# Four smear layers: the stretch between two layers rebuilt

## What was changed

The hardware loop over the layers becomes a Python loop, so each layer's instructions stand in the program once. In a layer's last channel the sum of the eighth product and the second part of the tail are added by PE (16 matmuls into one bank) and DVE, in place of GpSimd. The group sums of five of six channel pairs are formed ahead; PE adds the sixth, and the statistics' other parts come after the sum. Mean, variance and channel totals have PSUM columns of their own (MEAN, VAR, the ends of QT's banks). Step 0's mask work (all but its products) moves into the boundary's code, between the operations of the norm. For a layer's first two nodes, rows are spread on PE (wide, spread_first) and copied by ScalarE (lay_first) in place of the way through DRAM. zinv has four buffers, and look-ahead past the last block is left out. even_signal and next_signal, called below, are fetch_sig's copies, ordered so that all of the even channel's come first.

```diff
+        MEAN = WR[:, 3 * 512 - P + 2:3 * 512 - P + 2 + G]
+        VAR = WR[:, 3 * 512 - P + 2 + G:3 * 512 - P + 2 + 2 * G]
...
+            def lay_first(l, j):
+
+                eng.wait_ge(z_spun, 2 * l + j + 1)
+                wait(eng, prod_ready, past(l * C * N))
+                eng.activation(zspread[:, 0, j, :, :], IS[:, 0:2 * HALF].rearrange("p (r t) -> p r t", r=2),
+                               ACT.Copy).then_inc(z_laid, 1)
+
+            def begin_layer(l):
+                done, first = l * 4, l * C * N
+                take_squares(first + AHEAD, AHEAD)
                 eng.wait_ge(var_psum, l + 1)
-                eng.activation(rstd[:, :], IS[:, G:2 * G], ACT.Ln, bias=gneps[:, 0:1], scale=1.0 / (N * C * GE)).then_inc(act_done, 1)
+                eng.activation(rstd[:, :], VAR, ACT.Ln, bias=gneps[:, 0:1], scale=1.0 / (N * C * GE)).then_inc(act_done, 1)
                 eng.wait_ge(act_done, done + 1)
                 eng.activation(rstd[:, :], rstd[:, :], ACT.Exp, scale=-0.5).then_inc(rstd_ready, 1)
                 fetch_x(l * FETCHES, 512)
+                exponentials(first + 3, 3)
 
...
-                fetch_sig(l * FETCHES, l * C, 0, 0)
-                fetch_sig(l * FETCHES, l * C, 1, 512)
-
+                wait(eng, Yt_ready, past(l * C))
+                for part in range(2):
+                    even_signal(l * FETCHES, part)
+                for part in range(2):
+                    next_signal(part)
+                log_magnitude(first + 4, 4)
+                lay_first(l, 0)
+                inverse_root(first + 4, 4)
+                lay_first(l, 1)
...
+                if c == 0 and j == 0:
+                    return
...
+            def spread_first(l):
+
+                for j in range(2):
+                    eng.wait_ge(z_wide, 2 * l + j + 1)
+                    if j == 1:
+                        eng.wait_ge(z_laid, 2 * l + 1)
+                    for r in range(2):
+                        for k, n in ((0, P), (1, REST)):
+                            a = r * HALF + k * P
+                            for rows in HALVES:
+                                last = eng.matmul(IS[rows, a:a + n], wide[0:n, j, k, r * BI:(r + 1) * BI], cst[0:n, 0:n],
+                                                  start=True, stop=True)
+                    last.then_inc(z_spun, 1)
...
+                    if c == 0 and j == 0:
+                        spread_first(it // C)
+                        return
...
+                if last and j == N - 1:
+                    wait(eng, Et_re_ready, re_done(min(t + 2, TILES)))
+                    eng.wait_ge(Et_ready, past(t + 1))
+                    products_tm_piece(j, 1, HALF - TMP).then_inc(tm_psum, 1)
+                    return
...
+            def end_layer(l):
+
+                it = (l + 1) * C
+                eng.wait_ge(Et_ready, past(min(it * N + 1, TILES)))
+                second_smear(it).then_inc(t1_psum, 1)
+                eng.wait_ge(acc_done, past(adds(it)))
+                eng.wait_ge(prod_ready, past(it * N))
+                terms = [(of, v, to) for of in (acc[:, 0, :, :], prod[:, :, :])
+                         for v, to in enumerate((ident, con("turned", ALLP)))]
+                for k, n in ((0, P), (1, REST)):
+                    for i, (of, v, to) in enumerate(terms):
+                        last = eng.matmul(IS[0:n, 512 + k * P:512 + (k + 1) * P], of[:, v, k * P:k * P + n], to,
+                                          start=(i == 0), stop=(i == 3))
+                last.then_inc(last_psum, 1)
+                finish_y(it, 0)
+                if l < LAYERS - 1:
+                    transpose_weights(it * N + 1, 1)
+                    transpose_raw(it * N + 1, 1, 0).then_inc(wr_ready, 1)
...
+            def begin_layer(l):
+                first = l * C * N
+                together = con("samebatch", ALLP)
+                eng.wait_ge(Et_ready, past(first + 1))
+                eng.wait_ge(gsum_ready, l + 1)
+                eng.matmul(MEAN, together, part[:, 0, :], start=True, stop=False)
+                eng.matmul(MEAN, together, gsum[:, PAIRS - 1, :], start=False, stop=True).then_inc(mean_psum, 1)
+                eng.wait_ge(x_final, past(l * C))
+                transpose_raw(first + 1, 1, 1).then_inc(im_ready, 1)
+                eng.wait_ge(vtot_ready, l + 1)
+                eng.matmul(VAR, together, part[:, 1, :], start=True, stop=False)
+                eng.matmul(VAR, together, m2[:, PAIRS - 1, :], start=False, stop=False)
+                eng.matmul(VAR, cst[LOW, COLS["samebatch"][0]:COLS["samebatch"][0] + P], dev2[LOW, PAIRS - 1, :],
+                           start=False, stop=False)
+                eng.matmul(VAR, together, gtot[:, :], start=False, stop=True).then_inc(var_psum, 1)
+                transpose_squares(first + 4, 4)
+                eng.wait_ge(im_taken, l + 1)
+                fetch_x(l * FETCHES, 512)
+                eng.wait_ge(dchot_ready, l + 1)
+                one = dc[:, :, :].rearrange("p h a -> p (h a)")
+                eng.matmul(QT[:, 0, S:S + CP * N], together, dchot[:, :, :], start=True, stop=True)
+                eng.matmul(QT[:, 0, S + CP * N:S + CP * N + CP], con("rows2", ALLP), one, start=True, stop=True)
+                eng.matmul(QT[:, 1, S:S + CP * N], con("batchof", ALLP), dchot[:, :, :], start=True, stop=True)
+                for u in range(TMH):
+                    last = eng.matmul(QT[:, 2, S + u * CP:S + (u + 1) * CP], con(f"nodeof{u}", ALLP), one, start=True, stop=True)
+                last.then_inc(nb_psum, 1)
+                fetch_sig(l * FETCHES, 0, 0)
+                fetch_sig(l * FETCHES, 1, 512)
+                transpose_weights(first + 2, 2)
+                transpose_raw(first + 2, 2, 0).then_inc(wr_ready, 1)
+                eng.wait_ge(sig_taken, 2 * (l * FETCHES + 1))
...
+                if it % C > 0:
+                    eng.tensor_tensor(Yt[:, :, :], tail[:, :, 0, :], IS[:, 2 * P:4 * P].rearrange("p (k q) -> p k q", k=2),
+                                      ALU.add).then_inc(u_ready, 1)
+                else:
+                    eng.tensor_tensor(tail[:, :, 0, :], tail[:, :, 0, :], tail[:, :, 1, :], ALU.add).then_inc(tail_added, 1)
+                    eng.wait_ge(tail_added, it // C)
+                    eng.wait_ge(last_psum, it // C)
+                    eng.sem_inc(dve_gate, 1)
+                    eng.tensor_tensor(Yt[:, :, :], tail[:, :, 0, :], IS[:, 512:512 + 2 * P].rearrange("p (k q) -> p k q", k=2),
+                                      ALU.add).then_inc(Yt_ready, 1)
 
...
+            def partial_sums():
+                then(eng.tensor_reduce(part[:, 0, :], gsum[:, 0:PAIRS - 1, :].rearrange("p c g -> p g c"), AX.X, ALU.add))
+                then(eng.tensor_reduce(part[:, 1, :], m2[:, 0:PAIRS - 1, :].rearrange("p c g -> p g c"), AX.X, ALU.add))
+
...
+            def begin_layer(l):
+                first = l * C * N
+                eng.wait_ge(mean_psum, l + 1)
+                then(eng.tensor_scalar(mean[:, :], MEAN, 1.0 / (N * C * GE), None, ALU.mult))
                 then(eng.scalar_tensor_tensor(gtmp[:, :, :], mean[:, :].unsqueeze(1).to_broadcast([P, PAIRS, G]), -float(GE),
                                               gsum[:, :, :], ALU.mult, ALU.add))
                 then(eng.scalar_tensor_tensor(dev2, gtmp[:, :, :], 1.0 / GE, gtmp[:, :, :], ALU.mult, ALU.mult))
-                then(eng.tensor_tensor(dev2, dev2, m2[:, :, :], ALU.add))
-                then(eng.memset(dev2[HALVES[1], PAIRS - 1, :], 0.0))
-                eng.tensor_reduce(gtot[:, :], dev2.rearrange("p c g -> p g c"), AX.X, ALU.add).then_inc(vtot_ready, 1)
+                eng.tensor_reduce(gtot[:, :], dev2[:, 0:PAIRS - 1, :].rearrange("p c g -> p g c"), AX.X, ALU.add).then_inc(vtot_ready, 1)
+
+                mask_transposed_im(first + 1, 1, im_taken)
+                magnitudes(first + 3, 3, (2,))
+                eng.tensor_copy(lcol[:, 0:2], pcol[:, 1:3, l])
+                eng.tensor_copy(lcol[:, 2:3], pcol[:, 4:5, l])
+                eng.tensor_copy(lrow[:, 0:2, :], prow[:, 1:3, l, :])
+                then(eng.tensor_copy(lrow[:, 2:3, :], prow[:, 3:4, l, :]))
+
                 eng.wait_ge(rstd_ready, l + 1)
                 normalise(l * FETCHES, 0)
...
+                mask_natural(first + 1, 1, l * C * 2 * TMH)
+                mask_transposed_re(first + 1, 1, Et_ready)
...
+                eng.wait_ge(sig_even_ready, l * FETCHES + 1)
+                for j in range(2):
+                    v = sigs[0].rearrange("p k (q i) -> p k q i", i=N)[:, 0:2, B:3 * B, j]
+                    eng.tensor_tensor(wide[:, j, :, :].rearrange("p k (q i) -> p k q i", i=N),
+                                      v.unsqueeze(3).to_broadcast([P, 2, 2 * B, N]),
+                                      zinv[:, j, 0:2].unsqueeze(2).unsqueeze(3).to_broadcast([P, 2, 2 * B, N]),
+                                      ALU.mult).then_inc(z_wide, 1)
+
```

(157 more changed lines are left out.)

106 lines of the change are left out of this document (56 added, 50 removed).

## The computation

```python
def layer(x, knowledge_mask, polarization, gauss_mean, gauss_std):     # x is the group-normed input
    half = S // 2 + 1
    sig = fft(x)
    mask = softmax(|knowledge_mask|, axis=-2) * exp(1j * angle(knowledge_mask))
    corr = mean(irfft(sig[:, :, None] * conj(sig)[:, None]))
    sm = einsum('bics,jcst->bijct', sig, mask)
    colA = sig[:, None] * sm
    tm = einsum('bjct,jcst->bjcs', sig, mask)
    colB = sig[:, :, None] * tm[:, None]
    entangled = cos(pol) * irfft(colA) + sin(pol) * irfft(colB)
    mix = exp(-0.5 * square((corr - mean_i) / std_i))
    return sum(mix * entangled + (1 - mix) * x[:, :, None], axis=2) / N

for l in range(4):
    x = x + layer(groupnorm32(x), *params[l])
```

## The kernel as it stood

| what | value |
|---|---|
| median of 3 runs | 2604.26 us (2601.72 to 2605.37) |
| profiled execution, its own time and span | 2613.72 us, 2611.9 us |
| busy: PE, ACT, POOL, DVE | 90%, 88%, 82%, 82% |
| granted PE clock, whole span (share of full speed) | 0.977 |
| 680 to 690 us: PE, DVE, ACT, POOL busy, clock | 1.94, 3.82, 0.00, 0.45 us, 0.59 |
| 690 to 700 us: the same | 4.61, 5.62, 1.20, 0.00 us, 0.50 |
| 70 to 630 us (within a layer): the same | 526.94, 471.79, 516.87, 485.33 us, 1.00 |

### Profiler output for the unedited kernel

One profiled execution on the slowest core, in us unless ns is written; L12 is line 12 of the kernel. 1 busy time (PEld: TensorE's weight loads), 2 busy tenths in 40 slices (PEclk: granted clock), 3 DMA queues, 4 the chain that ended last, 5 costly groups with the idle time before them and its releaser, 6 DMA issues.

```text
span 2611.9 us, 71763 instructions
## 1 busy us (share of the span) xinstructions
PE 2356.2 (90%) x24644; PEld 2220.3 (85%) x24644; DVE 2129.5 (82%) x5594; ACT 2288.0 (88%) x3468; POOL 2130.6 (82%) x1939
## 2 busy tenths in 40 slices
PE   3899999999699999999969999999996999999997
PEld 2898998989589989898858888989986888898897
DVE  5788888888578888888858888888886888888887
ACT  5899999999489999999949989999984999899997
POOL 2789889888488898888848888898984888888987
PEclk8999999999799999999989999999997999999999
DMA  5577677766367676766636767776663676676765
GB/s 194 186 225 217 204 221 227 224 210 209 106 210 224 213 219 215 224 212 214 213 107 215 223 195 227 220 225 214 213 211 103 221 227 200 212 224 208 220 215 160
DMA packets 291939, 535.82 MB, mean 205 GB/s; under 512 B 17128, under 2 KB 153704, under 8 KB 291432
## 3 DMA queue, kind: packets, MB, share of 16 engines
q1 hardware_dynamic: 291560, 531.00, 65.1%
HBM read 495.07 MB, written 35.86 MB: 203 GB/s over the span
## 4 chain that ended last, share of the span: by engine, by line
PE 26%; ACT 13%; DMA 11%; DVE 10%; issue 10%; POOL 6%; SPq 2%; DVEq 1%; POOLq 0%; ACTq 0%
PE IS L670 8%; DMA zspread<-z_rows 6%; DMA z_rows<-zrow 5%; ACT squares L402 4%; PE WR L630 4%; ACT wT L409 4%; DVE expT L888 3%; PE QT L630 3%; PE IS L630 3%; ACT expT L417 3%; PE IS L761 3%; POOL wT L499 2%; POOL qsum L493 2%; PE WR L694 2%; PE IS L785 2%
## 5 line engine op out<-in xcount | busy, mean ns | idle before, releaser
L493 POOL TENSOR_TENSOR qsum<-squares 128x1152 f32<-128x1152 f32 x357 | 753.0, 2109 | 99.5 <-ACT squares L402 99.2
L402 ACT ACTIVATE squares<-raw 128x2304 f32<-128x2304 f32 x358 | 755.7, 2111 | 2.4 <-POOL qsum L493 2.4
L417 ACT ACTIVATE expT<-expT,negk 128x384 f32<-128x384 f32 x1065 | 644.3, 609 | 76.2 <-DVE negk L891 74.1
L499 POOL TENSOR_TENSOR wT<-wT,expT 128x768 f32<-128x768 f32 x355 | 650.8, 1833 | 64.0 <-ACT expT L417 61.7
L888 DVE CUSTOM_DVE_ANT_0 expT<-QT,wT 128x384 f32<-128x384 f32 x1065 | 533.4, 550 | 97.1 <-ACT wT L411 75.1
L409 ACT ACTIVATE wT<-QT,tiny 128x1152 f32<-128x1152 f32 x356 | 433.2, 1217 | 80.9 <-PE QT L630 76.2
L670 PE MATMUL IS<-En,sig_even 128*128 128x193 f32 x2304 | 436.4, 340 | 57.2 <-DVE prod L932 39.5
L670 PEld LDWEIGHTS IS<-En,sig_even 128*128 128x128 f32 x2304 | 383.2, 194 | 86.1 <-issue 86.0
L630 PE MATMUL QT<-cst,qsum 128*128 128x128 f32 x3204 | 414.0, 275 | 22.3 <-DVE kmax L888 12.1
L411 ACT ACTIVATE wT<-wT 128x1152 f32<-128x1152 f32 x356 | 415.3, 1167 | 11.3
L630 PEld LDWEIGHTS QT<-cst,qsum 128*128 128x128 f32 x3204 | 362.6, 142 | 30.4 <-issue 24.0
(11 more groups left out here) (139 smaller groups left out, 3117.8 us busy)
## 6 DMA issues: line engine op xcount, KB each, us to landing
raw<-L_knowledge_mask SPq DMA_DIRECT2D x358, 1152.0 KB, 7.6
zspread<-z_rows SPq DMA_DIRECT2D x352, 193.0 KB, 3.3
z_rows<-zrow SPq DMA_DIRECT2D x352, 96.5 KB, 3.1
dft<-dft_table SPq DMA_DIRECT2D x1, 1152.0 KB, 16.8
xall<-x SPq DMA_DIRECT2D x1, 576.0 KB
out<-xall SPq DMA_DIRECT2D x1, 576.0 KB, 5.0
cst<-consts_table SPq DMA_DIRECT2D x1, 516.0 KB
xall<-x SPq DMA_DIRECT2D x1, 480.0 KB
```

Of the source, the lines that this page charges most:

```text
L402: eng.activation(squares[:, :, :], raw[:, j % RAW, :, :], ACT.Square).then_inc(squares_ready, 1)
L417: e = eng.activation(a, a, ACT.Exp, bias=negk[:, j % 4, k:k + 1], accum_out=zsum[:, j % 4, k:k + 1])
L493: eng.tensor_tensor(qsum[:, j % 2, :, :], v[:, :, :, 0], v[:, :, :, 1], ALU.add).then_inc(qsum_ready, 1)
L499: eng.tensor_tensor(w[:, 0:2, :], w[:, 0:2, :], e[:, 0:2, :], ALU.mult)
```

## A guess before measuring

Pace set by the chain over ACT, POOL, PE and DVE, with serial stretches between layers; 12 us at each of three boundaries (36), about 6 in layer 0 and 6 at the end, together 48: 2556 us, range 2536 to 2580.

## Measured

Change in run time: -2.9%.

The changed kernel takes 2524.86 us (2521.7 to 2532.51) against 2602.99 us of the kernel before on the same chip: a ratio of 0.9705, 95% interval 0.9679 to 0.9731, 78 us less by the medians. I had forecast 2556 us, 47 us less.

What follows compares the result with a forecast made beforehand.

Steps and rivals of the forecast that it cites:

- Inside a layer the change alters almost nothing: Within each layer: pace still set by the same chain over ACT, POOL, PE and DVE; no gain counted.
- writing the layers out should cost nothing: Whole program: no cost, since the instruction queue already moved 3.44 MB in 210 packets, taken as fetching in every pass.
- The branch back: Between layers: the 3.07 us of issue before the group totals goes, counted within the 7 us saved up to the normalisation.
- The rows through DRAM: From the DFT's end to the first product, 10.8 us: PE spreads the rows instead, only 2 us taken per boundary.
- The front of the boundary: Last product to normalisation, 19.9 us: 7 us saved; the DFT's start after the normalisation: about 1 us.
- the second product would follow sooner: After a boundary's first product: step 0's transposes, exponentials and masks are already done, 2 us saved.
- Start and end: Layer 0 keeps only the boundary's front half, about 6 us; the program's end gains about 6 us.
- the unused look-ahead: At the program's end: look-ahead tiles nobody uses and the last product's sum go, together about 6 us.
- The feared cost: Straight-line fetching stalls the engines: 38 of 210 packets at 2.8 us add 106 us, giving 2662 us; slower 0.04.

## Afterwards

### Why the prediction was wrong

The change made the kernel 78 us faster, where I had forecast 47 us and a range that ended 11 us above the measured time. The direction was right. The larger mistake was one term set to zero; the next was a term taken at a third of its size and counted at three places in place of four. The rest of the sum was too high, which hid a part of both. Put together from single edits, with their own times of the kernel before: 37 us for writing the layers out, 22 for the rows spread on PE, 22 for all other edits, 81 in all where the medians of the result differ by 78.

**Main cause: writing the layers out is the largest single part, 37 of 78 us.** With the loop over the layers written out as the only edit, the kernel fell from 2605.75 to 2568.75 us. In the hardware loop the layer's number is in a register, and the semaphore waits that depend on it have register instructions: the loop executed 71763 instructions, 5884 of them on registers, the written-out kernel 67417 and none on registers, with the same work on the data. Written out but with the number kept in a register, the kernel executed 71747 instructions, 5880 of them on registers, and took 2599.34 us, against 2610.14 us of the kernel before beside it. So of the 37 us about 11 belong to three branches back, and about 26, the difference of the two gains, to the register sums (taken from the ratios to the kernel before in place of the medians, 39, 9 and 30 us).

**"Inside a layer the change alters almost nothing" and "writing the layers out should cost nothing" are the steps that failed.** I asked only whether straight code could cost more fetching, and put the gain at zero, but for the 3 us of issue at each boundary. I looked at the work of a step, which is the same in both, and not at its waits. The trace leaves those instructions out of the busy times, but they can be read: before, the page counts 71763 instructions, and 60289 operations over its engines; and the program's text waits on sums with the layer's number in it. My reading, which no run shows by itself: a pipeline of four engines that hand over to each other several times in a step of some 6.8 us (596.6 us over 88 steps) pays for a later start at some of the handovers. Within a layer, first to last product, the profiled executions took 596.6 us on average before, 594.1 us written out with the register kept, 588.5 us written out with constants, and 586.0 us with the whole change.

How the register instructions delay the work is not shown here. Their times do not simply add up: with the register kept, the 2000 of them on PE's sequencer alone took 67.6 us in sum, more than the 26 us that the kernel lost. The Trainium skill's page "Perfetto Trace Analysis", section "Sequencer-only Instruction (DRAIN, etc)", says that for an instruction of the sequencer alone the sequencer itself waits for the semaphores, and fetches the next one only after its execution and push. In the program before, 2529 of the 5884 register instructions do carry a wait, which fits; no run tells this from their bare number.

**The branch back: counted, though not under its name.** I saw 3.07 us of issue ahead of the group totals and counted them in the boundary's gain, rightly: with the loop of four passes made two loops of two, the one boundary without a branch had 0.36 us there against 3.12 us, and the kernel went from 2605.75 to 2602.23 us, 3.5 us less.

**The rows through DRAM: taken as 2 us at three boundaries, measured 5.8 at the first, and gained at the start as well.** The change spreads a layer's first rows by matmuls in place of two hops through DRAM. I argued that two spreads and two copies in one bank would be a chain as long as most of the hops. In the trace each spread of 16 matmuls takes 0.89 us and each copy 0.49 us, and the first product needs only the first pair. The first product follows the DFT's end by 4.94 us, 10.76 before. With the way through DRAM put back alone, the kernel took 2547.17 us, 22.3 us more than 2524.86 (18 by the two kernels' ratios to the kernel before), or 4.6 to 5.6 us for each of four layer starts; the two hops took 7.9 us from the first issue to the product. A part of this is the order in that version, which copies the rows for DRAM late, so 22 us is rather the upper end. The forecast sum had 6 us for it.

**The front of the boundary: right at the boundary.** Last product to normalisation shrank by 6.56 us (forecast 7), normalisation to DFT by 0.97 (forecast 1). Of the 6.56 us, 3.5 come with the writing out: the kernel that is only written out already needs 16.37 us there, against 19.87 before and 13.31 after the change. That the second product would follow sooner was right in kind, 0.92 us where I forecast 2: it still stands behind the second row's spread and 12 matmuls of its own.

**Start and end: smaller than forecast, and the start right by luck.** The first product comes 4.8 us earlier, where I forecast 6 from the boundary's front half alone. But the first DFT starts 1.45 us later than before (64.14 against 62.69 us): the front half brought nothing here. Behind the DFT the first product follows 5.8 us sooner, and with the rows put back through DRAM it came at 82.05 us, later than the 79.96 of before. So the gain is that of the rows, which I had not counted at the start. The stretch behind the last product is 2.9 us shorter (forecast 6 with the unused look-ahead). All the edits but the writing out and the spread on PE bring 21.6 us together, the difference of 2568.75 and 2547.17 us, where the forecast had some 33 (48, less 9 for the issue at three boundaries and 6 for the rows).

**Straight code and fetching.** I took it that the loop's code is fetched in every pass, so that straight code would cost no more. The feared cost did not come, and the runs bear this out: the two instruction queues moved 4.82 MB before, 4.33 MB after the change, and 4.58 MB in straight code with as many instructions as the loop executes (71747 against 71763).

### What to carry to other kernels

Where a hardware loop's number enters semaphore waits, count the register instructions in a step before calling the loop free: here 5880 of them cost about 26 us, and three branches back about 11. A loop body that is fetched anew on every pass, as this one was, had nothing to lose in fetching from being written out. In a serial stretch, a broadcast through DRAM is worth replacing by matmuls and copies when both hops end last in the chain, even if the replacement is a chain of its own; add up that chain from rows before discounting it.

### What the runs showed of the hardware

The boundary's 36 DFT matmuls took 4.26 to 7.22 us in these traces, for the same work, by the granted clock. In each pair the first window lies ahead of the DFT and the second is the DFT's own, of the kernel before and then of the changed one; columns busy us of PE, PEld, DVE, ACT, POOL, then the granted clock, the DMA's share and GB/s:

```profile
684.00:699.50 15.50, 4.47 (x17) 3.71 (x17) 7.40 (x25) 1.20 (x4) 0.00 (x0) 0.50 0.01 4
699.50:706.70 7.20, 7.18 (x36) 7.03 (x36) 3.66 (x13) 2.07 (x8) 0.00 (x0) 0.57 0.00 1
```

```profile
671.00:680.30 9.30, 7.20 (x31) 6.30 (x31) 7.46 (x22) 2.80 (x9) 0.23 (x1) 0.56 0.01 2
680.30:687.20 6.90, 6.90 (x40) 6.90 (x41) 5.09 (x18) 1.62 (x6) 2.15 (x2) 0.60 0.48 171
```

Before the DFT of the kernel before, PE was granted 0.50 of full speed, the 1.2 GHz level, in a stretch where it was busy for 4.47 of 15.50 us; in the changed kernel it was busy for 7.20 of 9.30 us and granted 0.56. In both kernels most of the DFT still ran at the lower level (0.57 and 0.60). With the rows through DRAM again, the DFT of the same boundary ran at a granted clock of 1.00 and took 4.26 us:

```profile
685.00:689.50 4.50, 4.50 (x43) 4.50 (x43) 4.33 (x13) 0.91 (x4) 2.38 (x2) 1.00 0.01 4
```

So at this boundary the changed kernel leaves an estimated 2.6 us to the clock (6.90 less 4.26), in a stretch where PE's work is on the path. How busy PE was just before does not tell the two apart: with the rows through DRAM it was busy for 7.29 of the 10 us ahead of the DFT, much as in the changed kernel. What makes the level rise was not tried.

Behind the first product it is the other way round. With the rows through DRAM PE waited 4.52 us for that product, and its next 12 matmuls took 4.20 us at 0.50; in the changed kernel they took 2.23 us at 1.00:

```profile
702.20:706.50 4.30, 4.24 (x14) 4.06 (x15) 2.91 (x9) 1.91 (x6) 3.10 (x3) 0.50 1.01 387
```

```profile
692.90:695.10 2.20, 2.20 (x18) 2.08 (x14) 1.81 (x8) 0.73 (x3) 2.18 (x2) 1.00 0.03 7
```
